# Spreading one block's routing and moving the last blocks' heads into the experts' loop

### What is the reference?

```python
y = ffn(layernorm(x), g1, ...)        # first stage: layernorm, silu(y @ W1a + b1a) @ W1b, residual
y = y * dcwhz                         # gate: a long convolution of the context
y = ffn(y, g2, ...)                   # second stage, W2a and W2b
x = x + tanh(g_xattn) * y
h = layernorm(x) @ Wm + bm            # third norm, "heads": 8 heads of 32
w = softmax(h_heads @ expert_emb)     # "logits", 16 experts
topw, topi = top_k(w, 2)              # "routing"
eo = gelu(h_heads @ W1[e] + b1[e]) @ W2[e] + b2[e]   # all 16 experts are computed
out = (eo of the two chosen * topw).sum(experts)
x = x + tanh(g_ffn) * (out @ Wo + bo)
```

### What was edited?

Block 0's fourteen routing steps on VectorE, which stood in steps 6 and 7, go to steps 4 to 7 and ahead of `second_out`. GpSimd's powers go ahead of the last two tiles of its low halves, its gates three blocks further ahead, and block 2's gate goes to VectorE. Blocks 6 and 7: the turns, norms and heads go from between the stages into iterations 1 to 8 of the experts' loop, and the logits of block 5 to iteration 8, those of 6 to iteration 12. The experts' first two `up` and `gelu` stand ahead of the last second layer. As PT is used by the turns until then, the pre-activations have the two buffers of PA alone up to `k` = 24. The experts' buffers in WK are laid out anew.

```diff
-LG_AT, EXP_AT = {22: 6, 24: 7}, 26
+LG_AT, EXP_AT = {8: 5, 12: 6, 24: 7}, 26
+ROUTE0 = {4: range(0, 4), 5: range(4, 5), 6: range(5, 10), 7: range(10, 14)}
+HEADS6, NORM7, TURN7, HEADS7 = 1, 4, 5, 8
+KP = 24
...
-        HB = [WK[:, 2048 * i:2048 * i + 2048] for i in range(NH)]
+        HB = [WK[:, 8192:10240], WK[:, 6144:8192], WK[:, 0:2048]]
...
+        def pre(k):
+            return PA[:, 1024 * (k % 2):1024 * (k % 2) + 1024] if k < KP else (PT, PA[:, 0:1024], PA[:, 1024:2048])[(k - KP) % 3]
...
# TensorE, the loop's head and its first iterations
+            up(0)
+            up(1)
+            weights_turned(0, take_pt("wt", 0, 0))
             pe.wait_ge(v_out, 15)
             pe.wait_ge(v_rd, 5)
             layer2(15, W2)
-            up(0)
-            up(1)
-            third_turn(6)
-            weights_turned(0, take_pt("wt", 0, 0))
-            pe.wait_ge(v_out, 16)
-            logits(5, PB[:, 0:512])
-            heads(6)
-            third_turn(7)
-            heads(7)
-            pe.wait_ge(v_rd, 6)
             pe.wait_ge(v_wo, 1)
             for n in range(N + 1):
+                if n == HEADS6:
+                    heads(6)
+                    pe.wait_ge(v_out, 16)
+                if n == TURN7:
+                    third_turn(7)
+                if n == HEADS7:
+                    heads(7)
...
# VectorE
             gate(0)
             gated_stats(0)
+            norm_shift(norm2(0))
             gate(1)
-            norm_shift(norm2(0))
+            gated_stats(1)
+            norm_shift(norm2(1))
+            gate(2)
             turn_lo(turn2(0))
             first_out(7)
             for s in range(NB):
                 if s >= 1:
                     turn_lo(turn2(s))
-                if s + 1 < NB:
-                    gated_stats(s + 1)
-                if s >= 2:
-                    norm_shift(norm3(s - 2))
-                if s + 1 < NB:
-                    norm_shift(norm2(s + 1))
+                    if s + 1 < NB:
+                        gated_stats(s + 1)
+                        norm_shift(norm2(s + 1))
+                for i in ROUTE0.get(s, ()):
+                    route(0, i)
                 if s >= 1:
                     second_out(s - 1)
...
                 second_sum(s)
-                if s >= 6:
-                    for i in range(7):
-                        route(0, 7 * (s - 6) + i)
+                if s >= 1:
+                    norm_shift(norm3(s - 1))
...
# ScalarE
+                if n == HEADS6:
+                    heads(6)
+                if n == NORM7:
+                    third_norm(7)
+                if n == TURN7:
+                    turn(turn3(7))
+                if n == HEADS7:
+                    heads(7)
...
# GpSimd
-            power(norm2(0))
+            power(norm2(1))
+            gate(3)
+            gate(4)
             for s in range(NB):
-                if s + 1 < NB:
+                if 1 <= s < NB - 1:
                     power(norm2(s + 1))
-                layer1_lo(8 + s)
+                layer1_lo(8 + s, range(2))
                 if s >= 1:
                     power(norm3(s - 1))
-                if s + 2 < NB:
-                    gate(s + 2)
+                layer1_lo(8 + s, range(2, 4))
+                if s + 5 < NB:
+                    gate(s + 5)
```

More of the change, by code:

```diff
@@ L175, in flamingo_kernel @@
         rm, rs_, rm2, rr, rm0 = (SM[:, 320 + 32 * i:352 + 32 * i] for i in range(5))
-        HB = [WK[:, 2048 * i:2048 * i + 2048] for i in range(NH)]
+        HB = [WK[:, 8192:10240], WK[:, 6144:8192], WK[:, 0:2048]]
         WB = [W1["h"][:, :].bitcast(F32), DC[:, 0:1024], W2["h"][:, :].bitcast(F32), W2["l"][:, :].bitcast(F32)]
[L178 to L182, removed]
+        PR = [WK[:, 3072:3584], WK[:, 3584:4096], SMX[:, 0:512]]
+        AC = [WK[:, 2048 + 512 * i:2048 + 512 * i + 512] for i in range(2)]
+        CM = {h: WK[:, 4096 + 512 * j:4096 + 512 * j + 512].bitcast(F16) for j, h in enumerate("hl")}
+        OB = [WK[:, 5120 + 512 * i:5120 + 512 * i + 512] for i in range(2)]
         pt_list = transposer_uses()
@@ L248, in flamingo_kernel @@
         a_hi, a_silu, a_co, a_hh, a_n2, a_n3 = (sem("a_" + n) for n in ("hi", "silu", "co", "hh", "n2", "n3"))
-        a_exp, a_wt, a_gelu = (sem("a_" + n) for n in ("exp", "wt", "gelu"))
+        a_exp, a_gelu = (sem("a_" + n) for n in ("exp", "gelu"))
         v_gs, v_w1l, v_ea, v_tap, v_whs, v_ctx = (sem("v_" + n) for n in ("gs", "w1l", "ea", "tap", "whs", "ctx"))
@@ L265, in pt_freed @@
             return {"turn": (v_lo, 2 * i + k + 1), "conv": (v_dc, NC),
-                    "head": (v_hl, 2 * i + k + 1), "wt": (a_wt, 1)}[kind]
+                    "head": (v_hl, 2 * i + k + 1), "wt": (v_wt, 1)}[kind]
         def po_freed(kind, i):
-            return {"down": (v_mul, i + 1), "fin": (v_fin, i + 1), "wt": (v_wt, i), "lg": (v_rd, i + 1)}[kind]
+            return {"down": (v_mul, i + 1), "fin": (v_fin, i + 1), "wt": (v_wt, i + 1), "lg": (v_rd, i + 1)}[kind]
         def xt_freed(t):
@@ L281, in gated @@
         def gated(b):
-            return (v_gate, b + 1) if b < 2 else (g_gate, b - 1)
+            return (v_gate, b + 1) if b < 3 else (g_gate, b - 2)
         def summed(n):
@@ L394, in keep_weights @@
             def keep_weights(b):
-                sp.wait_ge(*((v_wt, b) if b else (a_wt, 1)))
+                sp.wait_ge(v_wt, b + 1)
                 sp.dma_start(wtd.ap()[b, :, :], weighed(b)).then_inc(s_wt[b], 16)
@@ L416, in sync_program @@
             for m in range(4):
+                if m == 2:
+                    sp.wait_ge(p_l2, 16)
                 spread_weights(m)
             spread_heads(6)
-            spread_heads(7)
             for n in range(0, N, 2):
@@ L422, in sync_program @@
                     spread_weights(n // 2 + 4)
+                if n == 12:
+                    spread_heads(7)
                 if n % 32 == 22 and n // 32 + 1 < NB:
@@ L688, in tensor_program @@
                     gated_turn(s + 1)
+                else:
+                    third_turn(6)
             def up(k):
@@ L692, in up @@
                 b, g, e = iteration(n)
-                if k >= 3:
-                    pe.wait_ge(a_gelu, k - 2)
-                elif k == 2:
+                if k == KP:
                     pe.wait_ge(v_hl, 16)
+                elif k >= 2:
+                    pe.wait_ge(a_gelu, k - 1 if k < KP else k - 2)
                 if p == 0 and g == 0 and e == 0:
@@ L707, in up @@
                     for j in range(4):
-                        m = pe.matmul(PRE[k % 3][32 * j:32 * j + 32, 512 * q:512 * q + 512],
+                        m = pe.matmul(pre(k)[32 * j:32 * j + 32, 512 * q:512 * q + 512],
                                       EW1[0:98, 128 * e + 32 * j:128 * e + 32 * j + 32],
@@ L1148, in vector_program @@
                     less_max(s - 3, PB[:, 0:512])
[L1149 to L1157, removed]
             def down(n):
@@ L1191, in finish @@
                     in1=XR[:, 1024 * b + 256 * t:1024 * b + 256 * t + 256], op0=ALU.mult, op1=ALU.add).then_inc(v_fin, 1)
+            turn_lo(turn3(6))
+            weights(0, pt("wt", 0, 0))
+            second_out(7)
+            third_stats(7)
+            norm_shift(norm3(7))
+            heads_lo(6)
             for n in range(N + 1):
+                if n == TURN7 + 1:
+                    turn_lo(turn3(7))
+                if n == HEADS7 + 1:
+                    heads_lo(7)
                 if n in WT_AT:
@@ L1348, in scalar_program @@
                     turn(turn2(s + 1))
+                else:
+                    third_norm(6)
+                    turn(turn3(6))
             def gelu(k):
@@ L1353, in gelu @@
                 if k == 0:
+                    ac.wait_ge(g_slo, 64)
+                elif k == 2:
+                    ac.wait_ge(p_l2, 16)
+                elif k == 4:
                     ac.wait_ge(v_out, 16)
[L1355 to L1363, removed]
+                ac.activation(HB[n % NH][:, 1024 * p:1024 * p + 1024], pre(k)[:, :], ACT.Gelu, scale=1.0 / SC).then_inc(a_gelu, 1)
             gelu(0)
             gelu(1)
[L1366 to L1369, removed]
             for n in range(N + 1):
+                if n == HEADS6:
[6 more added lines that the diff above has]
+                    heads(7)
                 if n == EXP_AT:
@@ L1385, in power, with layer1_lo @@
                 po_.tensor_tensor(SM[:, o:o + n], SM[:, o:o + n], SM[:, 6:7].broadcast_to([128, n]), ALU.pow).then_inc(g_pow, 1)
-            def layer1_lo(j):
-                for n in range(4):
+            def layer1_lo(j, tiles=range(4)):
+                for n in tiles:
                     sh, sl = (S[h][:, 512 * n:512 * n + 512] for h in "hl")
@@ L1415, in pool_program @@
             for s in range(2, NB):
-                if s + 1 < NB:
-                    power(s + 1)
+                power(s + 1)
                 layer1_lo(s)
-            power(norm2(0))
+            power(norm2(1))
```

(11 more changed lines are left out.)

### What does the profiler show before the change?

One profiled execution on the slowest core, in us unless ns is written; L12 is line 12 of the kernel. 1 busy time (PEld: TensorE's weight loads), 2 busy tenths in 40 slices (PEclk: granted clock), 3 DMA queues, 4 the chain that ended last, 5 costly groups with the idle time before them and its releaser, 6 DMA issues.

```text
span 881.2 us, 23828 instructions
## 1 busy us (share of the span) xinstructions
PE 808.5 (92%) x9954; PEld 386.4 (44%) x9954; DVE 530.5 (60%) x963; ACT 671.0 (76%) x841; POOL 512.8 (58%) x392
## 2 busy tenths in 40 slices
PE   7987999787699898779989999999999999999996
PEld 2654566555455555423324343433343433334433
DVE  2999866553557576546636666566566565664443
ACT  3333555444567754369999999999999999999994
POOL 1162622324546452117748878778678787787675
PEclk9997999899999988889989999999999999999999
DMA  7790299961023221166535555555545555555551
GB/s 277 153 238 26 70 175 206 194 129 30 27 63 79 61 60 36 49 160 176 138 96 155 155 164 150 157 162 156 164 146 169 154 159 152 163 157 152 155 156 46
DMA packets 85027, 117.09 MB, mean 133 GB/s; under 512 B 13076, under 2 KB 65428, under 8 KB 84693
## 3 DMA queue, kind: packets, MB, share of 16 engines
q1 hardware_dynamic: 84920, 115.58, 50.5%
HBM read 101.32 MB, written 6.94 MB: 123 GB/s over the span
## 4 chain that ended last, share of the span: by engine, by line
PE 69%; ACT 12%; DVE 11%; POOL 4%; issue 3%; DMA 0%; POOLq 0%; ACTq 0%; SPq 0%; DVEq 0%
PE PB L720 22%; PE PA L708 15%; PE PT L708 8%; ACT WK L1358 7%; PE PB L531 7%; PE PA L514 4%; PE PB L730 2%; POOL WK L1391 2%; PE PB L571 2%; PE PA L475 2%; PE PT L607 1%; DVE SM L790 1%; PE PB L460 1%; DVE DC L900 1%; POOL SM L1385 1%
## 5 line engine op out<-in xcount | busy, mean ns | idle before, releaser
L1447 POOL TENSOR_TENSOR WK<-WK 128x512 f32<-128x512 f32 x240 | 322.6, 1344 | 121.9 <-DVE WK L1170 112.4
L1358 ACT ACTIVATE WK<-PA 128x1024 f32<-128x1024 f32 x342 | 356.3, 1163 | 2.3 <-PE PA L708 1.6
L720 PE MATMUL PB<-WK,EW 128*32 128x512 f32 x2048 | 265.7, 594 | 0.5 <-ACT WK L1358 0.5
L708 PE MATMUL PA<-RA,EW 98*32 98x512 f16 x2736 | 199.0, 381 | 5.0 <-ACT WK L1358 5.0
L1358 ACT ACTIVATE WK<-PT 128x1024 f32<-128x1024 f32 x170 | 197.5, 1161 | 3.8 <-PE PT L708 3.5
L1391 POOL TENSOR_TENSOR WK<-WK 128x512 f16<-128x512 f32 x64 | 94.4, 1493 | 114.0 <-ACT WK L1233 112.9
L708 PEld LDWEIGHTS PA<-RA,EW 98*32 98x32 f16 x2736 | 66.5, 95 | 156.9 <-issue 71.9
L708 PE MATMUL PT<-RA,EW 98*32 98x512 f16 x1360 | 103.7, 381 | 1.5 <-DVE DC L866 1.5
L1385 POOL TENSOR_TENSOR SM<-SM 128x4 f32<-128x4 f32 (+1 forms) x24 | 30.1, 1254 | 115.8 <-DVE SM L829 73.8
L720 PEld LDWEIGHTS PB<-WK,EW 128*32 128x32 f32 x2048 | 62.1, 111 | 54.4 <-DVE WK L1170 1.7
L1230 ACT ACTIVATE WK<-PA,CV 128x512 f16<-128x512 f32 x64 | 44.0, 687 | 48.3 <-PE PA L514 47.3
(11 more groups left out here) (176 smaller groups left out, 1091.4 us busy)
## 6 DMA issues: line engine op xcount, KB each, us to landing
RA<-wpd SPq DMA_DIRECT2D x128, 134.1 KB, 5.6
W1h<-wtd SPq DMA_DIRECT2D x128, 128.0 KB, 2.7
DC<-wtd SPq DMA_DIRECT2D x128, 128.0 KB, 2.8
W2h<-wtd SPq DMA_DIRECT2D x128, 128.0 KB, 2.7
W2l<-wtd SPq DMA_DIRECT2D x128, 128.0 KB, 2.7
WK<-in_x SPq DMA_DIRECT2D x16, 512.0 KB, 3.9
RA<-DC SPq DMA_DIRECT2D x96, 64.0 KB, 2.0
out<-WK SPq DMA_DIRECT2D x16, 256.0 KB, 2.8
```

The costliest lines, as they stand in the source:

```text
L708: m = pe.matmul(PRE[k % 3][32 * j:32 * j + 32, 512 * q:512 * q + 512], EW1[0:98, 128 * e + 32 * j:128 * e + 32 * j + 32], TS[0:98, h, 512 ...
L720: m = pe.matmul(o[32 * q:32 * q + 32, :], EW2[:, 32 * e:32 * e + 32], hb[:, 512 * q:512 * q + 512], start=True, stop=True)
L1358: ac.activation(HB[n % NH][:, 1024 * p:1024 * p + 1024], PRE[k % 3], ACT.Gelu, scale=1.0 / SC).then_inc(a_gelu, 1)
L1447: po_.tensor_tensor(AC[g], AC[g], PR[m % 3], ALU.add).then_inc(g_ac, 1)
```

### What were the times without the change?

| what | before |
|---|---|
| median of 3 runs | 887.68 us (887.09 to 892.47) |
| the profiled execution | 882.99 us, span 881.2 us |
| TensorE busy (PE) | 808.5 us, 92% |
| ScalarE busy (ACT) | 671.0 us, 76% |
| VectorE busy (DVE) | 530.5 us, 60% |
| GpSimd busy (POOL) | 512.8 us, 58% |
| granted TensorE clock, 300 to 320 / 320 to 340 / 390 to 400 us | 0.83 / 0.84 / 1.00 |
| share of the last-ending chain | PE 69%, ACT 12%, DVE 11%, POOL 4% |

### Did it help?

Change in run time: -3.3%.

| what | after |
|---|---|
| median of 4 runs | 857.40 us (855.96 to 858.42); the kernel before beside it 887.38 us (883.83 to 892.47) |
| ratio to before | 0.9669, 95% interval 0.9631 to 0.9707, so about 29 us faster |
| the profiled execution | 855.96 us, span 854.2 us |
| TensorE / ScalarE busy | 798.2 us, 93% / 671.7 us, 79% |
| VectorE / GpSimd busy | 540.5 us, 63% / 509.3 us, 60% |

What follows compares the result with a forecast made beforehand. Bounds: one round of TensorE, VectorE and ScalarE per block in the second stage, and ScalarE's gelu in the experts' loop. Savings of 9, 9 and 1 us, 887.7 - 19, gave 869 us, range 861 to 880.

Steps and rivals of the forecast that it cites:

- The routing, priced at 9 us: Second stage, two rounds with block 0's routing: spread over four rounds, most of 2 x 5.5 us comes back, counted 9.
- The head of the loop, priced at 9 us: Start of the experts' loop: gelu flows once the last second layer is done; 20.4 - 11 leaves 9 us saved.
- Gates and powers, priced at 1 us "either way": Start of the second stage: gates and powers shift a few microseconds either way; counted as 1 us saved.
- a gate on VectorE delays the first layer of block 0: Second stage's start, in the 893 us counter-case: gate and second statistics on VectorE delay that layer by 5 us.

### Why was the prediction wrong?

The prediction said 869 us, in a range of 861 to 880; the kernel takes 857.4, 29 us less than before. It priced three parts at 9, 9 and 1 us. The direction was right, and the first two prices were near what they cost. Below, a round is the time from the bias matmuls of one second layer to those of the next, in which each engine does its part for one block.

**The main cause of the outcome** is that three parts of the change each take idle stretches of TensorE or ScalarE out, and that the third, the order of gates, powers and shifts, priced at 1 us, is worth 6.7 alone and 9.9 on top of the routing (by the intervals, give or take 2 and 5 us). With the routing moved alone the kernel was 7.5 us faster than before (ratio 0.9915); with gates, powers and shifts alone 6.7 us (0.9924); with both 17.4 us (0.9804, and 0.9788 in a second timing); with the new head of the experts' loop as well 29 us (0.9669 and 0.9667). So the second stage, priced at 10 us, gives 17 to 19, and the head, priced at 9, gives 10 to 12 by the times (6.5 to 8.5 by the traces from the last second layer of the first stage on).

**The routing, priced at 9 us: right in size.** The prediction took two rounds of 23.7 us and expected most of their surplus over 18.2 back. With the routing alone, the last two rounds and the last second layer together went from 56.3 to 47.1 us. About 4 of these 9.2 us are matmuls that ran at full clock again (second layers of 5.35 and 7.01 us where they took 7.72 and 7.93, and shorter bias matmuls), which the prediction counted as waits. VectorE's idle time ahead of the second layer's store does take the routing steps: with the whole change, rounds that hold them take 18.3 us. The price depends on the other parts: with gates, powers and shifts moved, spreading the routing gave 8.6 us with the old head of the loop and 14.0 with the new one, each within some 5 us. The traces bear the difference out: with late routing, the last round took 23.2 us under the old head and 27.7 under the new one, as the transposes of block 6 then stand ahead of the last second layer and wait for the routing.

**The head of the loop, priced at 9 us: about right.** The prediction took 20.4 us from the last second layer to flowing gelus, and put 6 us of ScalarE's own work and 5 us of stalls against it. After the change, ScalarE's waits between 349.7 and 384 us sum to 5 us, and the stretch from the last second layer to the end is 8.9 us shorter. About 2.5 us go back ahead of it, since two expert groups and two groups of transposes now stand before the last second layer (the last two rounds and that layer take 44.9 us against 42.4 with the old head). Timed on one chip, the new head gave 10.2 us.

**Gates and powers, priced at 1 us "either way": the step that failed.** The prediction feared that a gate on VectorE delays the first layer of block 0. With gates, powers and shifts moved alone, the first second layer of the second stage began 20.5 us behind the last one of the first stage, before 18.0; but with the routing moved alone, which leaves this stretch as it was, it was 19.7, so most of this delay is not shown to be the gate's. The prediction gave this part 1 us without a working, and it did not follow GpSimd's queue at the stage's start. In the kernel before, one round took 27.0 us there, and the timelines of GpSimd, VectorE, ScalarE and TensorE show why:

```profile
227.69 5.41 POOL L1391 TENSOR_TENSOR WK<-WK 128x512 f16<-128x512 f32 x4 [3.59 <-ACT WK L1233]
233.07 1.00 POOL L1385 TENSOR_TENSOR SM<-SM 128x4 f32<-128x4 f32 x1
234.04 2.34 POOL L1401 TENSOR_TENSOR XR<-XR,DC 128x1024 f32<-128x1024 f32 x1
238.52 1.01 POOL L1385 TENSOR_TENSOR SM<-SM 128x4 f32<-128x4 f32 x1 [2.14 <-DVE SM L803]
```

```profile
236.41 1.41 DVE L790 BATCH_NORM_STATS2 SM<-XR 128x6 f32<-128x256 f32 x4 [3.54 <-POOL XR L1401]
...
238.54 2.07 ACT L1253 ACTIVATE DC<-XR,SM 128x256 f32<-128x256 f32 x4 [6.50 <-DVE SM L816]
...
240.66 1.97 PE L491 MATMUL PT<-ID,DC 128*128 128x128 f32 x8 [5.43 <-ACT DC L1253]
```

Four low halves (line 1391), a power (line 1385) and a gate (line 1401) follow one another on GpSimd; the statistics of the next block on VectorE wait 3.54 us for the gate, the shift of the third norm (line 816) stands behind these statistics in VectorE's order, ScalarE's norm waits 6.50 us for the shift, and TensorE idles 5.43 us for that norm. With gates, powers and shifts moved this round took 18.9 us. With the gates alone it took 23.2, with power and shift alone 24.7, so neither does it by itself. How the 6.7 us split between them stays open: the intervals of the two single runs (each about 5 us faster) overlap with that of all moved, and the run with all moved also has block 1's statistics and shift made earlier. The early shift acts a second time, in the round in which ScalarE loads tables for two exps: that round fell from 19.9 to 18.3 us, with power and shift alone too, and the second layer behind it took 5.36 us, not 7.73. (With the gates alone the round stayed at 19.9 us and that layer was fast all the same, so the clock there is not the shift's doing for certain.)

**What all three parts have in common is the clock.** In the kernel before, the granted clock was 0.50 to 0.55, that is 1.2 GHz for most or all of a 5 us window, behind five idle stretches of TensorE between 235 and 385 us. The 48 matmuls of a second layer took 7.7 to 7.9 us behind three of them, and 5.35 us at 2.4 GHz. Three second layers, in part at half clock, cost 7.3 us, their bias matmuls 1.3 (1.01 for 0.59 us), a turn and a first layer near 242 us about 2, and the turn and heads of block 7 about 2.5: some 13 us. In the profile after the change the clock is 1.00 in every window from 255 to 400 us, and about 4 us of slow matmuls are left, near 210 and 249 us. So some 10 of the 27 us between the two profiles (spans of 881.2 and 854.2 us) are faster matmuls and not shorter waits; TensorE's busy time, 808.5 us before and 798.2 after, says the same. The Trainium skill ("TensorE: Matmul & The Clock Gate", section "What's actually happening") says that "the default state is throttled, and activity releases the throttle"; these traces agree, with 0.50 and 0.55 right behind waits of 5.43 and 4.53 us and 1.00 one window later. The prediction had this inside its rounds of 23.7 us without naming it, so it did not ask which other waits pay twice.

**What is left.** The first stage, which the change hardly touches, reached its last second layer at 193.4 to 202.0 us in the profiles of the kernels timed here. That is as large as a whole part of the change, so a part is read both from the times and from that mark on. Two executions of the changed kernel reached it at 195.3 and 193.4 us, two of the kernel with the old head at 199.8 and 202.0 us: the two kernels differ by more than the executions of one, though their first stages are the same. Two executions each are a hint and no more, and the cause is open. No run put the old order of gates, powers and shifts back into the changed kernel, so what they are worth beside the new head is not measured.

### What carries over to other kernels?

When a change reorders several queues at once, follow the slowest of them through one whole round before giving a part "either way": a round of 27 us next to rounds of 18 in the same stage is a price tag. A wait that TensorE spends idle costs its length and, where the granted clock falls behind it, slower matmuls too (here up to 2.6 us in one second layer); look at the clock of the window behind each wait. The prices of parts that share a round need not add up: undo each alone, and put each in alone, as one of them may be what another needs.

### What did the runs show of the hardware?

The clock did not follow from the wait alone. In the kernel before, TensorE waited 1.81 us for VectorE ahead of the transposes at 308.97 us, and the clock of the window from 310 to 315 us was 0.50. With only the gates moved, the same wait of 1.81 us stood in the same place. The two lines, before and with the gates moved:

```profile
308.97 1.27 PE L491 MATMUL PT<-ID,WK 128*128 128x128 f32 x8 [1.81 <-DVE DC L866]
...
312.77 1.17 PE L491 MATMUL PT<-ID,WK 128*128 128x128 f32 x8 [1.81 <-DVE DC L866]
```

With the gates moved, the windows around and behind it kept the clock:

```profile
310.00:315.00 5.00, 2.43 (x36) 1.00 0.05 13
315.00:320.00 5.00, 5.00 (x46) 1.00 0.39 93
```

These are two kernels, but two executions of one kernel show the same. With the routing, gates, powers and shifts moved and the old head of the loop, TensorE waited 2.13 us ahead of the last second layer in both:

```profile
345.17 0.59 PE L526 MATMUL PB<-BR,ON 33*128 33x512 f16 x2 [2.13 <-DVE DC L976]
...
349.42 0.59 PE L526 MATMUL PB<-BR,ON 33*128 33x512 f16 x2 [2.13 <-DVE DC L976]
```

The layer began at 345.7 us in the first execution and at 349.9 us in the second. The windows in which it ran have a clock of 1.00 in the first and of 0.67 in the second:

```profile
345.00:350.00 5.00, 4.83 (x42) 1.00 0.37 86
...
350.00:355.00 5.00, 5.00 (x33) 0.67 0.34 80
```

The second layer took 5.41 us in the first and 7.04 us in the second. So a wait of about 2 us may or may not cost a slow second layer, 1.6 to 2.4 us here, even from one execution of a kernel to the next. The Trainium skill ("TensorE: Matmul & The Clock Gate", section "What's actually happening") calls the count of slow matmuls at a kernel's start "run-variable"; these two executions show such a difference in mid-kernel, behind a wait.
